# Two score matmuls instead of three in a one-layer image and text transformer, with GpSimd splitting three of four attention head pairs

## The diff under test

The squares move into the contraction's other half. `shift_keys` holds a copy of a head's high rows and -1/2 in the other 64 rows, `shift_queries` a copy of the high rows and the squares in the other 64. The matmul of `high_low` with `low_high` gives the two cross products of high and low; the matmul of `shift_keys` with `shift_queries` gives high times high and minus half of the squares, so two matmuls take the place of three. ScalarE squares each head straight into `shift_queries` (one instruction more for each pair of heads), and GpSimd makes the copies of the high rows for all heads in four instructions (`copy_keys`), which the first scores of an image wait for. GpSimd also makes the high and the low part of the first three pairs of heads of each image (`halves_of_pairs`), which ScalarE and VectorE made before; these keep the fourth. ScalarE's copies of the next image's turned rows stand after heads 4, 5 and 6 and not all in head 5, and VectorE's low parts of them stand after the third pair and not after the second. The probabilities have three buffers and not four, and the values of two heads share one block of ones.

```diff
@@ -119,7 +119,7 @@
         patches = sb("patches", [P, 2, KC, NPATCH], F32R)
         h = [sb(f"h{p}", [P, NT, D]) for p in range(2)]
         rows = [sb(f"rows{p}", [P, NT, D]) for p in range(2)]
-        v = [sb(f"v{p}", [P, NT, HEADS, P]) for p in range(2)]
+        v = [sb(f"v{p}", [P, NT, HEADS // 2, 3 * HD]) for p in range(2)]
@@ -127,12 +127,12 @@
         low_high = sb("low_high", [P, HEADS, SE], F32R)
-        squared = sb("squared", [P, HEADS // 2, SE])
-        rounded_squares = sb("rounded_squares", [P, HEADS // 2, SE], F32R)
-        minus_half = sb("minus_half", [P, 2, P], F32R)
+        squared = [r[:].rearrange("p t d -> p (t d)")[:, 0:HEADS // 2 * SE].rearrange("p (k s) -> p k s", k=HEADS // 2) for r in rows]
+        shift_keys = sb("shift_keys", [P, HEADS, SE], F32R)
+        shift_queries = sb("shift_queries", [P, HEADS, SE], F32R)
         pick_squares = sb("pick_squares", [P, 2])
-        PROBS = 4
+        PROBS = 3
         probs = sb("probs", [P, PROBS, NT, SE])
         denoms = sb("denoms", [P, 2, SE])
@@ -158,18 +158,18 @@
-        raw_tok, raw_proj = staged(probs, "a b c", KC), staged(probs, "a b c", DC)
+        KH = KC // 2
+        raw_tok, raw_proj = (staged(probs, "a b c", KH), staged(rows[0], "a b", KH)), staged(probs, "a b c", DC)
-        tv_gain, tv_bias = (t[0:E].rearrange("p a b -> p (a b)")[:, 0:D] for t in (denoms, squared))
+        tv_gain, tv_bias = (t[0:E].rearrange("p a b -> p (a b)")[:, 0:D] for t in (denoms, h[1]))
-        KH = KC // 2
-        splits = ((tok_wT[:, :, 0:KH], raw_tok[:, 0:KH], tok_w[:, 0:KH]), (tok_wT[:, :, KH:KC], raw_tok[:, KH:KC], tok_w[:, KH:KC]),
+        splits = ((tok_wT[:, :, 0:KH], raw_tok[0], tok_w[:, 0:KH]), (tok_wT[:, :, KH:KC], raw_tok[1], tok_w[:, KH:KC]),
@@ -195,6 +195,7 @@
+        keys_copied, early_high, early_low = pair("keys_copied"), pair("early_high"), pair("early_low")
@@ -219,7 +220,8 @@
             return [7, 5, 6] if 2 * i + p + 1 == B else [7, 2, 3]
         HP2 = HEADS // 2
-        QUERY_STEPS = 6
+        EARLY_PAIRS = HP2 - 1
+        QUERY_STEPS = 7
         def half(hd):
@@ -311,6 +313,15 @@
                     nc.gpsimd.tensor_tensor(patches[:, 1], raw_patches[:], patches[:, 0].bitcast(F32),
                                             ALU.subtract).then_inc(patch_split, 1)
+                def copy_keys(i, p):
+
+                    pool.wait_ge(squares_ready[p], QUERY_STEPS * HP2 * (i + 1))
+                    for k in range(2):
+                        for n, dst in enumerate((shift_keys, shift_queries)):
+                            if k or n:
+                                pool.wait_ge(keys_copied[p], 4 * i + 2 * k + n)
+                            nc.gpsimd.tensor_copy(dst[half(k), k::2, :], high_low[half(k), k::2, :].bitcast(F32)).then_inc(keys_copied[p], 1)
+
                 def begin(i, p):
                     pool.wait_ge(top_ready[p], i + 1)
                     nc.gpsimd.partition_all_reduce(top_all[p][:], top[p][:], P,
@@ -320,10 +331,29 @@
                         nc.gpsimd.tensor_tensor(h[p][0:n, t, :], h[p][0:n, t, :], proj_bias[0:n, :],
                                                 ALU.add).then_inc(biased[p], 1)
+                def halves_of_pairs(i, p):
+
+                    if i:
+                        pool.wait_ge(keys_copied[p], 4 * i + 4)
+                    pool.wait_ge(biased[1 - p], NT * (i + p))
+                    for k in range(EARLY_PAIRS):
+                        pool.wait_ge(divided[p], HEADS * i + 2 * k + 2)
+                        nc.gpsimd.tensor_copy(xT[p][:, 0, k, 0:S], attn[:, k % 2, 0:S]).then_inc(early_high[p], 1)
+                        pool.wait_ge(early_high[p], EARLY_PAIRS * i + k + 1)
+                        nc.gpsimd.tensor_tensor(xT[p][:, 1, k, 0:S], attn[:, k % 2, 0:S], xT[p][:, 0, k, 0:S].bitcast(F32),
+                                                ALU.subtract).then_inc(early_low[p], 1)
+
                 def unit(i, p, j, has_next, has_second):
+                    halves_of_pairs(i, p)
                     if has_second:
                         split_patches(2 * i + 2 + p)
+                        pool.wait_ge(patch_split, 2 * i + 2 + p)
+                    if has_next:
+                        if not has_second:
+                            pool.wait_ge(biased[1 - p], NT * j + NT)
+                        copy_keys(j, 1 - p)
+                        pool.wait_ge(keys_copied[1 - p], 4 * j + 4)
                     pool.wait_ge(x2_ready[p], NT * i + NT)
                     for t, (at, n) in enumerate(TILES):
                         nc.gpsimd.tensor_tensor(h[p][0:n, t, :], h[p][0:n, t, :], norm_bias[0:n, :],
@@ -350,6 +380,9 @@
                 nc.gpsimd.memset(v[0][:], 1.0).then_inc(init, 1)
                 pool.wait_ge(rows_ld, ROWS)
                 begin(0, 0)
+                pool.wait_ge(biased[0], NT)
+                copy_keys(0, 0)
+                pool.wait_ge(keys_copied[0], 4)
                 pool.wait_ge(w_low, GATE + 1)
                 nc.gpsimd.memset(v[1][:], 1.0).then_inc(init, 1)
@@ -448,7 +481,7 @@
                     for t, (at, n) in enumerate(TILES):
                         for k in range(HP2):
                             m = pe.matmul(ps[0:n, QSQ_BANK, t * HEADS + 2 * k:t * HEADS + 2 * k + 2],
-                                          squared[:, k, at:at + n], pick_squares[:], start=True, stop=True)
+                                          squared[p][:, k, at:at + n], pick_squares[:], start=True, stop=True)
                     m.then_inc(qsq_mm[p], 1)
                 def sums_of_squares(i, p):
@@ -466,14 +499,14 @@
                         pe.wait_ge(exp_done[p], NT * HEADS * i + k - 1)
                     dst, keys = ps[0:n, k % 2, 0:SE], high_low[:, hd, at:at + n]
-                    pe.matmul(dst, keys, high_low[:, hd, :], start=True, stop=False)
-                    pe.matmul(dst, keys, low_high[:, hd, :], start=False, stop=False)
-                    pe.matmul(dst, minus_half[:, hd % 2, 0:n], rounded_squares[:, hd // 2, :],
+                    pe.matmul(dst, keys, low_high[:, hd, :], start=True, stop=False)
+                    pe.matmul(dst, shift_keys[:, hd, at:at + n], shift_queries[:, hd, :],
                               start=False, stop=True).then_inc(score_mm[p], 1)
                 def first_scores(i, p):
                     pe.wait_ge(queries_split[p], 2 * HEADS * (i + 1))
+                    pe.wait_ge(keys_copied[p], 4 * i + 4)
                     pe.wait_ge(roots[p], 2 * i + 2)
                     scores(i, p, 0, 0)
                     scores(i, p, 0, 1)
@@ -487,7 +520,7 @@
                         if s == 0 and hd >= 3:
                             pe.wait_ge(divided[p], HEADS * i + hd - 2)
-                        m = pe.matmul(ps[:, PV_BANKS[hd % 3], 0:SE], v[p][0:n, s, hd, :], probs[0:n, hd % PROBS, s, :],
+                        m = pe.matmul(ps[:, PV_BANKS[hd % 3], 0:SE], v[p][0:n, s, hd // 2, hd % 2 * HD:hd % 2 * HD + P], probs[0:n, hd % PROBS, s, :],
                                       start=(s == 0), stop=(s == NT - 1))
                         if s == NT - 1:
                             m.then_inc(pv_mm[p], 1)
@@ -515,9 +548,14 @@
                     if i + p == 0:
                         pe.wait_ge(w_low, PROJ + 1)
                     banks, last = proj_banks(i, p), 2 * i + p + 1 == B
+                    if not last:
+                        pe.wait_ge(aT_low[p], i + 1)
                     for k in range(HP2):
-                        pe.wait_ge(aT_low[p], HP2 * i + (k + 1 if last else HP2))
+                        if k < EARLY_PAIRS:
+                            pe.wait_ge(early_low[p], EARLY_PAIRS * i + k + 1)
+                        elif last:
+                            pe.wait_ge(aT_low[p], i + 1)
                         for t, (at, n) in enumerate(TILES):
                             for r, (wk, xk) in enumerate(PARTS):
                                 m = pe.matmul(ps[0:n, banks[t], :], xT[p][:, xk, k, at:at + n], wp[:, wk, k, :],
@@ -633,9 +671,9 @@
                             src = ps[half(hd), QT_BANKS[k], 0:SE]
                             nc.scalar.copy(high_low[half(hd), hd, :], src).then_inc(squares_ready[p], 1)
                             nc.scalar.copy(low_high[other(hd), hd, :], src).then_inc(squares_ready[p], 1)
-                        for dst in (squared, rounded_squares):
-                            nc.scalar.activation(dst[:, k, :], ps[:, QT_BANKS[k], 0:SE], ACT.Square)\
-                                .then_inc(squares_ready[p], 1)
+                            nc.scalar.activation(shift_queries[other(hd), hd, :], src, ACT.Square).then_inc(squares_ready[p], 1)
+                        nc.scalar.activation(squared[p][:, k, :], ps[:, QT_BANKS[k], 0:SE], ACT.Square)\
+                            .then_inc(squares_ready[p], 1)
                 def softmax_roots(i, p):
@@ -663,7 +701,7 @@
                         k = hd // 2
```

(27 more changed lines are left out.)

## The program it belongs to

```python
h = concatenate([tokens(x), txt], axis=1)                  # 273 x 512 for each image
h = h + attention(layernorm(h))
h = h + feed_forward(layernorm(h))                         # weights mixed by gates for each image

def attention(x):
    q, v = heads_of(x @ W_qkv)                             # 8 heads of 64; keys are the queries
    qsq = sum(q * q, axis=-1)
    dots = einsum('bhtd,bhsd->bhts', q, q)
    score = -(qsq[..., :, None] + qsq[..., None, :] - 2.0 * dots)
    a = sqrt(sum(q * q, axis=(2, 3)))                      # one number for each head
    scale = 1.0 / (a * bmax + 1e-10)                       # bmax: largest norm of a token
    attn = softmax(100.0 * score * scale, axis=-1)
    return einsum('bhts,bhsd->bhtd', attn, v) @ W_proj + b_proj
```

## Where the time went without the edit

| | |
|---|---|
| time, median of 3 runs | 711.76 us (710.88 to 713.41) |
| the profiled execution, its own time | 710.92 us |
| its span on the slowest core | 709.0 us (the cores: 703.3 to 709.0) |
| mean granted TensorE clock of the cores | 0.965 to 0.976 |
| busy over the span: TensorE, VectorE, ScalarE, GpSimd | 94%, 71%, 63%, 48% |
| TensorE busy, 0 to 100 us | 91.3 us, granted clock 0.93 and 0.90 in its halves |
| TensorE busy, 190 to 220 us | 28.6 us, clock 1.00; ScalarE 22.1, VectorE 14.6, GpSimd 4.1 us |
| TensorE busy, 220 to 250 us | 27.8 us, clock 0.83 |
| TensorE busy, 300 to 700 us (feed-forward) | 386.7 us, clock 0.99 |

### One profiled run, no edit

One profiled execution on the slowest core, in us unless ns is written; L12 is line 12 of the kernel. 1 busy time (PEld: TensorE's weight loads), 2 busy tenths in 40 slices (PEclk: granted clock), 3 DMA queues, 4 the chain that ended last, 5 costly groups with the idle time before them and its releaser, 6 DMA issues.

```text
span 709.0 us, 13178 instructions; the slowest of 8 cores (703.3 to 709.0 us)
## 1 busy us (share of the span) xinstructions
PE 668.8 (94%) x4771; PEld 608.6 (86%) x4771; DVE 505.4 (71%) x927; ACT 449.3 (63%) x1069; POOL 342.5 (48%) x263
## 2 busy tenths in 40 slices
PE   8988999999999898999999999999999999999970
PEld 4767778887878776799999999999999999999970
DVE  3794774367357536164798889988898889988767
ACT  3446550873386273237678878787878878787561
POOL 2432201402020200227668787787878787877315
PEclk9998999999999799999999999999999999999995
DMA  9900004000200260198855776668655776585103
GB/s 229 277 2 1 1 1 138 1 1 24 81 0 1 86 214 0 37 276 257 238 170 180 229 241 170 198 196 266 191 192 179 245 235 172 192 236 154 58 7 126
DMA packets 25218, 97.54 MB, mean 138 GB/s; under 512 B 3250, under 2 KB 3378, under 8 KB 21826
## 3 DMA queue, kind: packets, MB, share of 16 engines
q1 hardware_dynamic: 25122, 96.67, 44.6%
q10 hardware_dynamic: 32, 0.03, 0.0%
HBM read 89.98 MB, written 6.72 MB: 136 GB/s over the span
## 4 chain that ended last, share of the span: by engine, by line
PE 52%; DVE 2%; DMA 2%; ACT 1%; issue 0%; DVEq 0%; SPq 0%
PE ps L1184 23%; PE ps L1197 14%; PE ps L1218 13%; DMA base<-shared_W 2%; PE ps L1245 1%; DVE out_stats L1506 1%; DVE tv_pool L1516 0%; DVE tv L1523 0%; PE ps L1234 0%; ACT sums L1312 0%; PE ps L1216 0%; DVE products L1530 0%; ACT tv_pool L1300 0%; DVE tv L1530 0%; PE ps L1239 0%
## 5 line engine op out<-in xcount | busy, mean ns | idle before, releaser
L1395 POOL TENSOR_TENSOR sums<-sums,products 128x512 f32<-128x512 f32 x210 | 273.6, 1329 | 100.7 <-ACT products L1339 67.3
L1339 ACT ACTIVATE products<-tv_pool,pool_gates 128x256 f32<-128x256 f32 x420 | 187.5, 505 | 3.3 <-DMA tv_pool<-tv_W_pool 3.0
L1184 PE MATMUL ps<-gates,tv 128*128 128x64 f32 x1536 | 181.9, 271 | 0.8 <-DVE w L1443 0.8
L1184 PEld LDWEIGHTS ps<-gates,tv 128*128 128x128 f32 x1536 | 180.9, 192 | 1.5 <-issue 1.0
L1271 ACT CAST w<-ps 128x512 fp32r<-128x512 f32 x98 | 57.5, 586 | 89.2 <-DVE ps L1438 86.8
L1218 PE MATMUL ps<-hid,w 128*128 128x274 f32 x768 | 112.8, 293 | 0.0
L1218 PEld LDWEIGHTS ps<-hid,w 128*128 128x128 f32 x768 | 102.3, 189 | 0.0
L1443 DVE TENSOR_TENSOR w<-ps,w 128x512 fp32r<-128x512 f32 x98 | 67.3, 687 | 24.4 <-ACT w L1271 23.6
L1461 DVE TENSOR_TENSOR acc<-ps,acc 128x546 f32<-128x546 f32 x120 | 83.3, 714 | 0.1
L329 POOL TENSOR_TENSOR h<-h,norm_bias 98x512 f32<-98x512 f32 (+1 forms) x12 | 15.1, 1284 | 137.3 <-DVE rows L809 137.3
L1438 DVE TENSOR_TENSOR ps<-ps,base 128x512 f32<-128x512 f32 x98 | 67.4, 688 | 6.1 <-PE ps L1184 6.0
(11 more groups left out here) (174 smaller groups left out, 949.9 us busy)
## 6 DMA issues: line engine op xcount, KB each, us to landing
tv<-tv_W SPq DMA_DIRECT2D x90, 512.0 KB, 7.9
tv_pool<-tv_W_pool SPq DMA_DIRECT2D x16, 1024.0 KB, 6.3
base<-shared_W SPq DMA_DIRECT2D x16, 512.0 KB, 7.4
x_scratch<-xT SPq DMA_DIRECT2D x2, 1096.0 KB, 6.3
x<-x_scratch SPq DMA_DIRECT2D x2, 1096.0 KB, 14.1
v<-w_qkv SPq DMA_DIRECT2D x2, 1024.0 KB, 17.9
tv<-tv_W SPq DMA_DIRECT2D x1, 2048.0 KB, 12.1
raw_patches<-x SPq DMA_DIRECT2D x3, 588.0 KB
```

The lines of the kernel that those rows point to most:

```text
L1184: m = pe.matmul(in_bank(c, k)[:, :, n * STRIPE:(n + 1) * STRIPE], lhs, gates[:], start=True, stop=True)
L1339: nc.scalar.activation(products[:, n // 2 % PRODUCTS, k], tv_pool[tc % 2][:, e], ACT.Copy, scale=pool_gates[:, 2 * pair + k, e:e + 1]).the ...
L1395: nc.gpsimd.tensor_tensor(total, total, products[:, m % PRODUCTS], ALU.add).then_inc(pooled, 1)
```

## Forecast, written ahead of the run

TensorE, nearly always busy in the attention, was taken as the bound: 4 x 2.5 us gained, 1.5 lost before the queries, 2.3 lost at the start, about 1 gained at low clock; 7 us less, 704.8 us, range 700.5 to 709.5.

## On the chip

The edit cost 2.9% of the run time.

| | before | after |
|---|---|---|
| time | 711.32 us median of 4 (710.26 to 713.41) | 751.1 us median of 4 (731.97 to 805.86) |
| ratio of comparable executions | | 1.029, 95% interval 1.0248 to 1.0331 |
| span of the profiled execution | 709.0 us | 730.1 us (the cores: 724.1 to 730.1) |
| mean granted TensorE clock of the cores | 0.965 to 0.976 | 0.934 to 0.943 |
| last image's gate matmuls done (the warming matmul behind them begins), median of the cores | 291.1 us | 290.3 us |

In two of the four executions the cores of one die ran at a much lower clock than the other die, as single executions of any kernel here do; the ratio leaves them out. The kernel became slower by 2.9%, some 20 us.

The account below looks back on a forecast made before the run.

Parts of the forecast that it names:

- the one from a shorter attention to a shorter program: In each image's attention TensorE is nearly always busy, so a shorter chain there shortens the program; 7 us less in all.
- its only term for the clock: Score matmuls removed save more where TensorE's clock is low: about 1 us more gained over the program.
- Each image gains 2.5 us: Attention, 24 score matmuls (3.1 us) fewer per image: 1.2 us gained before the first wait, 0.3 to the second, 1.0 to the last.
- 2.3 us lost at the start: First image: GpSimd's four copies, some 1.1 us each after bias additions, move the first scores from 54.55 to about 57 us.
- 0.5 us for three images before the queries: VectorE's low parts of the next image come later, after the third pair, costing some 0.5 us for three images; 1.5 us summed.
- GpSimd's splitting: In the attention, GpSimd's 1.2 us of work for a pair frees ScalarE and fits into the 5 us between pairs.
- The strongest way to the other side: Every pair bound by the reciprocal's chain, first image's copies 1.96 us each, 2 us waits in three images: 714 us; slower 0.08.

## Afterwards

### Why the prediction was wrong

The forecast was 704.8 us, 7 us less than before. Measured were about 732 us, 1.029 times the time before, some 20 us more than before. The main cause is a fall of TensorE's clock where the two parts of the program join. The step that failed is the one from a shorter attention to a shorter program: the prediction carried each gain of the attention through to the end and put down nothing for what follows the attention; its only term for the clock was a gain of about 1 us at the lower level.

**The cause of the 20 us: the granted clock falls at the join of the two parts.** In the changed kernel the last image's attention became 1.5 us shorter (25.1 us for 26.6), the clock's last rise came some 0.8 us later in it, and so the small gate products at the end of the first part came 40.8 to 41.2 us after that rise, not 43.1 to 43.4 us. There the clock fell from its higher level (1.00, 2.4 GHz) to its lower one (0.50, 1.2 GHz) on all eight cores of the profiled execution, and it did not come back while the feed-forward part mixed its weights in matmuls of 64 columns: 173 matmuls in 44.3 us where the kernel before did 329 in 43.9 us. Cores of one and the same kernel show the price: with the third score matmul done as a duplicate in the changed kernel, cores without the fall took 709.4 to 712.8 us and cores with it 725.7 to 732.6 us.

**That it is the place and not the amount of work** was shown by one edit in both kernels: 11 more warming matmuls of 512 columns, 2.4 us, just ahead of the gate products. The kernel before, with nothing of the change, went from 712.6 to 732.9 us, with the fall on eight of eight cores (gate products 45.4 to 45.7 us after the rise). The changed kernel lost the fall on seven of eight cores (43.1 to 43.5 us after the rise), and the execution in which no core fell took 714.85 us. Cores of one kernel part the same way: in the kernel before with the third score matmul left out in all images (732.0 us), a core at 43.05 us kept its clock and four at 41.5 to 41.8 us lost it. My first reason, that 24 fewer score matmuls in the last image's attention were too little work, fell: with these 24 done again the clock still fell on seven of eight cores (735.7 us). The Trainium skill, "TensorE: Matmul & The Clock Gate", "What's actually happening", says that the monitor behind the gate runs freely and is not started anew by the kernel; no run here looks at the monitor itself, they show only that a shift of the join by 2.3 or 2.4 us decides over the fall. The same page, in the same section, puts the penalty of the ramp at the start of sustained work below 1% of a typical kernel's span; the fall here, in the middle of the program, cost about 2.8% (20 of 711 us). Why 43 us is a safe place is not settled: between 43.5 and 43.7 us some cores fell and some did not, after a short fall just ahead of the join the distance did not separate them, and one core at 39.6 us, in the changed kernel with a shortened reciprocal, kept its clock too, so a shorter distance is not always worse.

**"Each image gains 2.5 us": missed in the second and third image, where the gain was nothing (22.5 us for 22.6 and 22.5).** The prediction named the right limit, VectorE's chain of reciprocal and multiplication that frees a bank of weighted values, but allowed 0.3 us up to the second wait and 1.0 us up to the last. Most of the faster scores ran into that chain: TensorE's waits for it grew from 0.7 to 2.2 us in the second image's attention. Two runs show it: taking the third matmul alone from the kernel before gave 0.8 us for an image, of 3.1 us of TensorE's work, and a reciprocal of half the columns in the changed kernel gave 2.4 us (20.1 us for 22.5). So the term of 2.5 us should have been 0.8 us. The rest of the change took these 0.8 us back, a cost that the prediction put at nothing: with two score matmuls the kernel before takes 21.7 us and the changed one 22.5. By the traces the first of ScalarE's copies of the next image's turned rows, moved ahead into the fifth head, waits 1.0 us for TensorE there and takes 0.49 us, ahead of the copy of the denominators, and the second reciprocal begins 11.2 us behind the first weighted values and not 10.0 us; this was read, and not tested by putting the copy back. In the last image 1.5 us were gained, and in the first, whose steps run partly at the lower clock, 2.5 us.

**"2.3 us lost at the start": the right mechanism, and 3.5 us in its place.** GpSimd's four copies took 1.09 to 1.10 us each, as forecast from the cast, but stood behind the bias additions, which ended at 53.9 us on the core looked at where the forecast had 52.6 us, and the first image's first score began 3.5 us later behind the sums of its squares (3.9 us for 0.45). That took back more than the first image's gain.

**"0.5 us for three images before the queries": right in kind, too large.** The wait of the next image's queries for VectorE's late low parts was 0.2 us for an image. GpSimd's splitting fitted between the pairs (0.41 and 0.77 us, forecast 1.2 us together) and in the third image's attention of the core looked at no engine waited for it.

Put together, the first part should have gained some 7 us by the forecast and gained 0.8 us: 3.5 lost, 2.5, 0 and 1.5 gained, and the rest scatter of the start. The strongest way to the other side, named in advance as 714 us, held the mechanisms of the attention and none of the clock, and so gave no way to 732 us.

### What to carry to other kernels

Where a program has a stretch of tiny matmuls or a barrier between two dense parts, read the granted clock around it in the kernel before, and take a shift of that stretch by one or two microseconds as a risk of its own, above all when the matmuls that follow are small, as here: the fall here cost 20 us where the change was to gain 7. Test it by moving the stretch with a few full-size filler matmuls in the kernel before, an edit of one line. And before counting matmuls saved, follow the loop that frees their buffers: 3.1 us taken from TensorE were worth 0.8 to 1.0 us in the two middle images while a 1.87 us reciprocal stood in that loop, and a copy moved ahead of that loop's input is the likely reason that even these were lost.

### What the runs showed of the hardware

- The clock can fall though TensorE is busy: 4.34 of the 4.40 us ahead of the fall were busy with matmuls of 4, 32 and 512 columns. The same stretch of the kernel before, busy for 4.44 of 4.50 us, brought no fall. The Trainium skill, "TensorE: Matmul & The Clock Gate", "Why this matters for your kernels", asks for no long idle gaps between bursts; the 1.5 us gap of the barrier came after the fall here, so keeping gaps short was not enough.
- A fall at the join lasted 37.5 to 51.2 us, with TensorE up to 100% busy in it (40.9 of 40.9 us in the kernel before with 14 warming matmuls). It went on while TensorE did matmuls of 64 columns with a few of 512 between them; on core 1 of the changed kernel twelve matmuls of 274 columns came at 338.3 us and the clock rose at 341.7 us. The kernel before did the same matmuls of 64 columns at the higher level throughout.
- The eight cores differ: in one execution of one kernel some cores stayed up and others fell, the medians of their spans 16 us apart (the changed kernel with the 11 warming matmuls more) to 23 us (the kernel before without the last image's third score matmul), and the slowest sets the time.
